# Weights over 128 partitions, w2 in four parts, tables and images 4 and 5 on ScalarE's queue

## What was changed

Both weight tensors are laid out anew. The 784 pixels of a quarter were seven chunks of 112; they become one chunk of 16 and six of 128. The 196 hidden units were two halves of 98; they become 128 and 68. w1 comes in two DMAs (128 partitions, and a rest of 16), w2 in one of 128 partitions and two small ones (64 and 4) for each half of the pixels, and the second layer waits for each of the four parts by itself. The tables are issued by ScalarE at its start, and the loads of images 4 and 5 by ScalarE from its task list.

```diff
-CHUNK = 112
-CHUNKS = QUARTER // CHUNK
-HALF_HIDDEN = HIDDEN // 2
+CHUNK = P
+CHUNKS = -(-QUARTER // CHUNK)
+REST = QUARTER - (CHUNKS - 1) * CHUNK
+REST_HIDDEN = HIDDEN - P
+EVEN = 64
...
-        w2_sb = sb("w2_sb", [HALF_HIDDEN, 2, PIXELS])
+        w2_sb = sb("w2_sb", [P, 2, 2, QUARTERS, PIECE])
...
@@ block.sync
-            sp.dma_start(consts[:], table).then_inc(const_in, 16)
-            sp.dma_start(count_consts[:], count_table).then_inc(const_in, 16)
             load(0, 0)
             load(0, 1)
             load(1, 0)
             load(1, 1)
-            sp.dma_start(w1_sb[0:CHUNK], w1).then_inc(w1_in, 16)
-            sp.dma_start(w2_sb[:], w2).then_inc(w2_in, 16)
-            for n in range(2, SLOTS):
+            sp.dma_start(w1_sb[:, QUARTERS:, :], w1).then_inc(w1_in, 16)
+            sp.dma_start(w1_sb[0:REST, 0:QUARTERS, :], w1_rest).then_inc(w1_in, 16)
+            for half in range(2):
+                sp.dma_start(w2_sb[:, 0, half], w2[half]).then_inc(w2_in[2 * half], 16)
+                sp.dma_start(w2_sb[0:EVEN, 1, half], w2_rest[half, 0:EVEN]).then_inc(w2_in[2 * half + 1], 16)
+                sp.dma_start(w2_sb[EVEN:REST_HIDDEN, 1, half], w2_rest[half, EVEN:REST_HIDDEN]).then_inc(w2_in[2 * half + 1], 16)
+            for n in range(2, 4):
                 load(n, 0)
                 load(n, 1)
...
@@ block.tensor, first layer
-                    last = t.matmul(parts_ps[32 * q:32 * q + 32, :], pixels[:, 2 * c:2 * c + 32],
-                                    w1_sb[0:CHUNK, c, :], start=k == 0, stop=k == CHUNKS - 1)
+                    last = t.matmul(parts_ps[32 * q:32 * q + 32, :], pixels[0:m, 2 * c:2 * c + 32],
+                                    w1_sb[0:m, c, :], start=k == 0, stop=k == CHUNKS - 1)
...
@@ block.tensor, second layer
+                for c in range(first, end):
                     if pair == 0:
-                        pe.wait_ge(w2_in, 16)
-                for c in range(first, end):
+                        pe.wait_ge(w2_in[c], 32 if c % 2 else 16)
...
@@ block.scalar
+            act.dma_start(consts[:], table).then_inc(const_in, 16)
+            act.dma_start(count_consts[:], count_table).then_inc(const_in, 16)
             sc.preload_act_table(ACT.Sigmoid)
             last_unread = []
+
+            def load(n):
+                for h in range(2):
+                    cols = slice(h * CUT, (h + 1) * CUT)
+                    act.dma_start(xs[:, n % SLOTS, :, cols], x_v[n, :, :, cols]).then_inc(loaded[n % SLOTS][h], 16)
...
-                 (Q, 2, 3, 6), (R, 3, 0), (Q, 2, 6, 7), (U0, 3), (Q, 2, 7, 8), (Q, 3, 0, 1), (V, 2), (Q, 3, 1, 3),
+                 (Q, 2, 3, 6), (R, 3, 0), (I, 4), (Q, 2, 6, 7), (U0, 3), (Q, 2, 7, 8), (Q, 3, 0, 1), (V, 2), (Q, 3, 1, 3),
...
-                 (R, 4, 0), (V, 3), (R, 4, 1), (U0, 4), (Q, 4, 0, 2), (K, 3), (C, 4), (Q, 4, 2, 5), (A, 1), (U, 4),
+                 (R, 4, 0), (I, 5), (V, 3), (R, 4, 1), (U0, 4), (Q, 4, 0, 2), (K, 3), (C, 4), (Q, 4, 2, 5), (A, 1), (U, 4),
```

More of the change, by code:

```diff
@@ L68, in constants, with gate_kernel @@
     return table, np.concatenate([halves, wide_range, turns.view(np.uint16)], 1)
-def gate_kernel(nc, x, w1, w2, table, count_table, out):
+def gate_kernel(nc, x, w1, w1_rest, w2, w2_rest, table, count_table, out):
     images = x.shape[0]
@@ L93, in gate_kernel @@
         pixels = sb("pixels", [CHUNK, 2 * CHUNKS * QUARTERS + 30])
-        hidden = sb("hidden", [HALF_HIDDEN, 2, 3 * ROWS])
+        hidden = sb("hidden", [P, 2, 3 * ROWS])
         gates = sb("gates", [P, PIECE])
@@ L155, in gate_kernel @@
         net_ps = net_bank[:, 0:PIECE]
-        hidden_ps = net_bank[0:HALF_HIDDEN, PIECE:PIECE + 2 * ROWS]
+        hidden_ps = net_bank[:, PIECE:PIECE + 2 * ROWS]
         mean_ps, mean8_ps, var_ps = stat_bank[:, 0:1], stat_bank[:, 1:2], stat_bank[:, 2:2 + PARTS]
-        pixel_ps = stat_bank[0:CHUNK, 16:16 + CHUNKS * QUARTERS]
+        pixel_ps = stat_bank[:, 16:16 + CHUNKS * QUARTERS]
         parts_ps = net_bank[:, 0:HIDDEN]
@@ L163, in gate_kernel @@
         w1_in = sem("w1_in")
-        w2_in = sem("w2_in")
+        w2_in = [sem(f"w2_in_{i}") for i in range(4)]
         loaded = [[sem(f"loaded_{i}_{h}") for h in range(2)] for i in range(SLOTS)]
@@ L373, in to_pixels @@
                 for k in range(first, end):
-                    last = t.matmul(pixel_ps[:, k * QUARTERS:(k + 1) * QUARTERS],
-                                    group_sums[:, k * CHUNK:(k + 1) * CHUNK], coef,
+                    lo, m = (REST + (k - 1) * CHUNK, CHUNK) if k else (0, REST)
+                    last = t.matmul(pixel_ps[0:m, k * QUARTERS:(k + 1) * QUARTERS],
+                                    group_sums[:, lo:lo + m], coef,
                                     start=False, stop=k == CHUNKS - 1)
@@ L385, in first_layer @@
                         pe.wait_ge(pad_made, 2)
-                        pe.wait_ge(w1_in, 16)
+                        pe.wait_ge(w1_in, 32)
                     else:
@@ L395, in first_layer_of @@
             def first_layer_of(k):
+                m = CHUNK if k else REST
                 for q in range(QUARTERS):
                     c = k * QUARTERS + q
-                    last = t.matmul(parts_ps[32 * q:32 * q + 32, :], pixels[:, 2 * c:2 * c + 32],
-                                    w1_sb[0:CHUNK, c, :], start=k == 0, stop=k == CHUNKS - 1)
+                    last = t.matmul(parts_ps[32 * q:32 * q + 32, :], pixels[0:m, 2 * c:2 * c + 32],
+                                    w1_sb[0:m, c, :], start=k == 0, stop=k == CHUNKS - 1)
                 return last
@@ L406, in hidden_units @@
                     last = t.matmul(hidden_ps[:, ROWS * u:ROWS * u + ROWS],
-                                    parts_sb[:, u * HALF_HIDDEN:(u + 1) * HALF_HIDDEN],
+                                    parts_sb[:, 0:P] if u else parts_sb[:, REST_HIDDEN:HIDDEN],
                                     row_to_rows[:, 0:2].unsqueeze(1).to_broadcast([P, COPIES, 2]),
@@ L425, in second_layer_of @@
                 window = ROWS * (1 - half)
+                m = REST_HIDDEN if u else P
                 for q in range(QUARTERS):
-                    lo = (2 * q + half) * PIECE
-                    last = t.matmul(net_ps[32 * q:32 * q + 32, :], hidden[:, u, window:window + 2 * ROWS],
-                                    w2_sb[:, u, lo:lo + PIECE], start=c == 0, stop=c == 3)
+                    last = t.matmul(net_ps[32 * q:32 * q + 32, :], hidden[0:m, u, window:window + 2 * ROWS],
+                                    w2_sb[0:m, u, half, q, :], start=c == 0, stop=c == 3)
                 return last
@@ L637, in _ @@
             R, U0, U, C, Q, V, K = sum_rows, keep_pilot, keep_means, keep_sums, square, variance_of, keep_pixels
-            A, E, Z, D, G = parts, relu, sigmoid, split, copy_spread
+            A, E, Z, D, G, I = parts, relu, sigmoid, split, copy_spread, load
             run([(R, 0, 1), (C, 0), (U, 0), (V, 0), (K, 0), (R, 1, 1), (C, 1), (U, 1), (V, 1), (K, 1), (A, 0),
                  (E, 0), (Z, 0), (D, 0, 0), (D, 0, 1), (R, 2, 0), (U0, 2), (Q, 2, 0, 3), (R, 2, 1), (C, 2), (U, 2),
-                 (Q, 2, 3, 6), (R, 3, 0), (Q, 2, 6, 7), (U0, 3), (Q, 2, 7, 8), (Q, 3, 0, 1), (V, 2), (Q, 3, 1, 3),
+                 (Q, 2, 3, 6), (R, 3, 0), (I, 4), (Q, 2, 6, 7), (U0, 3), (Q, 2, 7, 8), (Q, 3, 0, 1), (V, 2), (Q, 3, 1, 3),
                  (R, 3, 1), (Q, 3, 3, 4), (C, 3), (K, 2), (G, 0, 2), (U, 3), (Q, 3, 4, 6), (G, 0, 4), (Q, 3, 6, 8),
-                 (R, 4, 0), (V, 3), (R, 4, 1), (U0, 4), (Q, 4, 0, 2), (K, 3), (C, 4), (Q, 4, 2, 5), (A, 1), (U, 4),
+                 (R, 4, 0), (I, 5), (V, 3), (R, 4, 1), (U0, 4), (Q, 4, 0, 2), (K, 3), (C, 4), (Q, 4, 2, 5), (A, 1), (U, 4),
                  (Q, 4, 5, 6), (E, 1), (Q, 4, 6, 7), (R, 5, 0), (Q, 4, 7, 8), (Z, 1), (V, 4), (D, 1, 0), (U0, 5),
@@ L827 @@
     from concourse.bass_utils import run_bass_kernel_spmd
-    w1 = np.asarray(L0_conv_W1).reshape(HIDDEN, 2, QUARTERS, PIECE).transpose(0, 2, 1, 3)
-    w1 = w1.reshape(HIDDEN, QUARTERS, CHUNKS, CHUNK).transpose(3, 2, 1, 0)
-    w1 = np.ascontiguousarray(w1.reshape(CHUNK, CHUNKS * QUARTERS, HIDDEN))
-    w2 = np.asarray(L0_conv_W2).T.reshape(2, HALF_HIDDEN, PIXELS).transpose(1, 0, 2)
-    w2 = np.ascontiguousarray(w2)
+    w1 = np.asarray(L0_conv_W1).reshape(HIDDEN, 2, QUARTERS, PIECE).transpose(2, 1, 3, 0)
+    w1 = w1.reshape(QUARTERS, QUARTER, HIDDEN)
+    w1, w1_rest = w1[:, REST:], w1[:, :REST]
+    w1 = w1.reshape(QUARTERS, CHUNKS - 1, CHUNK, HIDDEN).transpose(2, 1, 0, 3)
+    w1 = np.ascontiguousarray(w1.reshape(CHUNK, (CHUNKS - 1) * QUARTERS, HIDDEN))
+    w1_rest = np.ascontiguousarray(w1_rest.transpose(1, 0, 2))
+    w2 = np.asarray(L0_conv_W2).T.reshape(HIDDEN, QUARTERS, 2, PIECE).transpose(2, 0, 1, 3)
+    w2, w2_rest = np.ascontiguousarray(w2[:, REST_HIDDEN:]), np.ascontiguousarray(w2[:, :REST_HIDDEN])
     table, count_table = constants()
@@ L838 @@
     images = x.shape[0] // CORES
```

(3 more changed lines are left out.)

## The program it belongs to

```python
# x: 64 x 256 x 56 x 56 f32, W1: 196 x 3136, W2: 3136 x 196
def gn(v):                        # 32 groups of 8 channels, no scale or bias
    g = v.reshape(B, 32, 8, 56, 56)
    return ((g - mean(g)) / sqrt(var(g) + 1e-5)).reshape(v.shape)

y = mean(gn(x), axis=1).reshape(b, 3136)
y = relu(y @ W1.T)                # 196 hidden units
y = sigmoid(y @ W2.T)             # 3136 gates
idx = argsort(abs(y), axis=1)[:, :1568]
y[rows, idx] = 0                  # the lower half of the gates is cleared
out = x + y.reshape(b, 1, 56, 56) # the same for all 256 channels
```

## Where the time went without the edit

| What | Value |
|---|---|
| time, median of 3 runs | 205.28 us (205.0 to 205.28) |
| profiled execution, slowest core | 203.2 us span (8 cores: 197.3 to 203.2) |
| busy: PE, DVE, ACT, POOL | 141.8, 119.8, 88.1, 57.0 us |
| DMA moved | 56.72 MB, mean 279 GB/s |
| share of the chain that ended last: DMA w_sb<-w | 23% |
| w1 and w2, each | one DMA of 2401 KB |
| issue of the first store, of image 6's load, of image 7's load | 82.07, 94.80, 115.51 us |

### Profiler output for the unedited kernel

How to read it: one execution, slowest core, us unless ns; L and a number is a source line. 1 busy time by engine, 2 the same in 40 slices (tenths; PEclk the granted TensorE clock), 3 DMA queues, 4 the chain that set the end, 5 groups by cost and what they waited for, 6 DMA issues and landing times.

```text
span 203.2 us, 3356 instructions; the slowest of 8 cores (197.3 to 203.2 us)
## 1 busy us (share of the span) xinstructions
PE 141.8 (70%) x1251; PEld 62.4 (31%) x1251; DVE 119.8 (59%) x328; ACT 88.1 (43%) x225; POOL 57.0 (28%) x58
## 2 busy tenths in 40 slices
PE   0789869480889869999999899979889501127300
PEld 0223425350323316265352744235453100001000
DVE  0078854000046693894187477799788899889500
ACT  2003021010048995997899868589502620002100
POOL 0000101000030040720130203793206999009920
PEclk9979999878599995797999759999999955555555
DMA  5999999998999999996999989999703783708996
GB/s 99 316 309 327 338 220 219 222 227 180 403 303 307 338 335 324 355 404 217 258 319 396 270 214 336 409 347 345 296 0 133 294 363 163 316 0 299 364 356 248
DMA packets 12785, 56.72 MB, mean 279 GB/s; under 512 B 782, under 2 KB 2318, under 8 KB 12558
## 3 DMA queue, kind: packets, MB, share of 16 engines
q1 hardware_dynamic: 12768, 56.49, 85.1%
HBM read 30.80 MB, written 25.69 MB: 278 GB/s over the span
## 4 chain that ended last, share of the span: by engine, by line
PE 28%; DMA 23%; DVE 17%; ACT 15%; POOL 6%; issue 3%; SPq 2%; POOLq 1%; ACTq 0%; DVEq 0%
DMA w_sb<-w 23%; ACT marks L571 11%; PE net_bank L428 7%; PE sums_ps L325 5%; PE spread_ps L459 5%; DVE marks L786 4%; DVE small L788 4%; PE net_bank L399 4%; POOL xs L693 4%; DVE xs L729 3%; PE stat_bank L374 3%; ACT marks L533 2%; SPq L248 1%; POOL small L669 1%; DVE small L797 1%
## 5 line engine op out<-in xcount | busy, mean ns | idle before, releaser
L571 ACT ACTIVATE marks<-xs,small 128x784 uint8<-128x784 f32 x48 | 45.6, 950 | 1.3
L786 DVE TENSOR_SCALAR_CACHE_REDUCE marks<-gates,small 128x392 uint8<-128x392 f32 x40 | 24.8, 621 | 33.2 <-ACT gates L608 31.9
L729 DVE TENSOR_TENSOR xs<-xs,spread_ps 128x784 f32<-128x784 f32 x42 | 38.4, 966 | 8.2 <-PE spread_ps L459 8.0
L325 PE MATMUL sums_ps<-xs,consts 128*32 128x392 f32 x256 | 28.5, 540 | 4.8 <-DMA xs<-x 4.8
L471 PE MATMUL spread_ps<-count_consts 128*128 128x512 f16 x88 | 25.7, 425 | 4.7 <-DMA count_consts<-count_table 4.7
L693 POOL TENSOR_TENSOR xs<-xs,w_sb 128x784 f32<-128x784 f32 x14 | 25.4, 1841 | 11.4 <-ACT w_sb L629 11.4
L459 PE MATMUL spread_ps<-masks,count_consts 128*128 128x392 bf16 x64 | 21.3, 404 | 8.5 <-DVE masks L818 4.2
L740 DVE BATCH_NORM_STATS2 masks<-xs 128x6 f32<-128x392 f32 x32 | 15.4, 554 | 15.2 <-DMA xs<-x 15.2
L693 POOL TENSOR_TENSOR xs<-xs,gate_copy 128x784 f32<-128x784 f32 x8 | 14.9, 1864 | 25.5 <-ACT gate_copy L629 25.5
L428 PE MATMUL net_bank<-w_sb,hidden 98*32 98x392 f32 x128 | 14.9, 583 | 6.7 <-DMA w_sb<-w 6.7
L629 ACT COPY w_sb<-spread_ps 128x392 f32<-128x392 f32 x14 | 6.4, 490 | 28.9 <-PE spread_ps L459 28.9
(11 more groups left out here) (67 smaller groups left out, 144.9 us busy)
## 6 DMA issues: line engine op xcount, KB each, us to landing
xs<-x SPq DMA_DIRECT2D x16, 1568.0 KB, 28.2
out<-xs SPq DMA_DIRECT2D x18, 784.0 KB, 8.4
out<-xs SPq DMA_DIRECT2D x5, 1568.0 KB, 6.0
w_sb<-w SPq DMA_DIRECT2D x2, 2401.0 KB, 34.3
out<-xs SPq DMA_DIRECT2D x5, 392.0 KB, 3.5
out<-xs SPq DMA_DIRECT2D x1, 1176.0 KB, 6.5
consts<-table SPq DMA_DIRECT2D x1, 99.5 KB, 1.9
count_consts<-count_table SPq DMA_DIRECT2D x1, 89.5 KB, 3.5
```

Source lines behind the costliest of these rows:

```text
L325: last = t.matmul(sums_ps[32 * q:32 * q + 32, b, 0:PIECE], channel_to_rows, xs[:, n % SLOTS, t2, lo:lo + PIECE], start=t2 == 0, stop=t2 == 1)
L571: sc.activation(unread, xs[:, n % SLOTS, t2, lo:lo + CUT // 2], ACT.Square, bias=minus_shift[n % 2], accum_out=squares[n % 2][:, j:j + 1]) ...
L729: v.tensor_tensor(values, values, gate, ALU.add).then_inc(added, 1)
L786: v.tensor_scalar(ties, gate, value, None, ALU.is_lt, ALU.add, accum_out=below).then_inc(counted, 1)
```

## Timing with the edit

The edit cost 3.8% of the run time.

The changed kernel takes 213.96 us (median; 212.32 to 215.94) against 205.14 us before: 1.0379 times as long, 95% interval 1.0314 to 1.0445. It is slower, where the prediction said 198.3 us and faster. Some executions of every kernel fall into a slower state of the chip, and the ratios and intervals here leave these out, so they are not quite the quotients of the medians.

What follows compares the result with a forecast made beforehand. The arrival of the weights was taken to bound the start. 9.5 us gained there, less 2.5 lost to image 5's late load and ScalarE's issues, made about 7 net: 198.3 us, range 193 to 204.

Steps and rivals of the forecast that it cites:

- The weights limit the start, and a layout over 128 partitions brings them sooner: Start of the kernel: last weight near 40 us instead of 51.65, at 310 GB/s; gates 8 to 11 us earlier.
- This gain reaches the end nearly whole (9.5 us): After the start: later schedule is the same work, shifted, so 9.5 us gained, less 2.5 lost, about 7 net.
- Image 2 follows, just in time: After the first two images: image 2 follows within 10 us, just in time for the earlier gates.
- The late issue of image 5 costs about 2.5 us with the issues on ScalarE: Image 5's load, issued during pair 0's stores: a wait of some microseconds; with ScalarE's added issues, 2.5 us lost.
- The strongest way to slower: Weight rate stays near 219 GB/s whatever the layout, and image 5 comes 5 us late: 210 us; slower given 0.13.
- The tables on the other queue change about 1 us at most: Start of the kernel: issuing the tables on the other queue changes about 1 us at most.
- Four issues add 3 us to ScalarE's chain: ScalarE's own chain: four load issues, at SyncE's 0.6 to 1.07 us each, add about 3 us.

## Looking back

### Why the prediction was wrong

The main cause of the outcome is the hour and the queue of two loads. With images 4 and 5 put back behind image 3 on SyncE's queue and all else kept, the kernel took 200.64 us instead of 213.96; the kernel before, given nothing but those late loads, took 221.45 us instead of 205.54. They cost 13.3 us in the new layout and 15.9 us in the old one. The rest of the change gives 4.9 us (205.54 to 200.64 us; 3 to 7 by the interval), of which the weight layout by itself gave 2.6 (202.96 us) and the rest is not told from noise.

**The weights limit the start, and a layout over 128 partitions brings them sooner: right.** The DMA engines moved 292 GB/s in 25 to 39 us instead of 221 (over eight cores 272 to 292 instead of 221 to 262), and 283 instead of 226 from there to 45.87 us. Pair 0's gates came at 47.26 us instead of 57.05, 9.8 us earlier, within the 8 to 11 us forecast. The first layer began at 36.07 us, and the parts of w2 released the second at 43.97 and 45.87 us, where w1 near 36 and w2 near 42 to 45 us were forecast. That the weights merely stood further ahead in the queue is ruled out on the cores shown: worked out from the windows, both kernels had moved about 13 MB (12.8 and 13.0) when the last weights released TensorE. Which part of the layout does it, more partitions or shorter rows, was not tried.

**This gain reaches the end nearly whole (9.5 us): too large.** With the loads put back on SyncE's queue, pair 0's gates were 8.5 us earlier than before (48.53 against 57.05), pair 1's 6.5 us (93.33 against 99.88), and the span 5.1 us (198.1 against 203.2). Image 2's first row sum was only 6.5 us earlier (53.56 against 60.07 us), so 2.0 of the 8.5 had been given back there: its matmuls took 2.84 us for 16 at granted clock 0.50 (half of full speed, 1.2 of 2.4 GHz), against 1.52 us for the same 16 at 1.00 before. The medians of eight cores say the same of the size: 10.0 us earlier at pair 0's gates, 7.2 at pair 1's, 5.6 at the end. "Image 2 follows, just in time" held, as TensorE waited for it at most 1.8 us on any core of this kernel or the changed one; the next limit is image 3, for which the changed kernel's slowest core waited 3.04 us. How the rest is given back is not shown.

**The late issue of image 5 costs about 2.5 us with the issues on ScalarE: this is the step that failed, and it turned the sign.** The mechanism was named and its size was not worked out from its own numbers. The prediction had image 5 issued 11.75 us before its use and about 20 us for its arrival beside the stores. The difference is 8 us; the text called it "some microseconds" and put 2.5 into the sum. The trace shows 15.4 us from issue to release for the first half (78.52 to 93.89 us) and 24.9 us for the second (79.09 to 104.02 us). TensorE's two waits for image 5 add up to 5.6 us on that core and to 3.8 to 7.0 us over the eight, so they are about half of the 13.3 us at most; how the rest divides among the following is not shown. Three things were left out:

- The engines ran dry. SyncE's queue had nothing but a rest of image 3 from 60 us on (share 0.18 in 60 to 64 us), and image 4 was asked for at 63.39 us, as ScalarE's list has that issue behind a row sum that itself waited for image 3. In 60 to 64 us the engines moved 71 GB/s and in 64 to 70 us 193 GB/s, against 329 and 321 with the loads put back: (329 - 71) x 4 + (321 - 193) x 6 is 1.8 MB, or 5.6 us at 321 GB/s. That is the slowest core; the others moved 83 to 210 GB/s in 60 to 64 us, against 314 to 342 with the loads put back.
- The two queues shared the engines without regard to need. In the 25 us of image 5's second half, from its issue to the release of TensorE (79 to 104 us), the trace counts the two queues (packets, MB, share of 16 engines), q10 being ScalarE's:

```profile
q1 hardware_dynamic: 1026, 4.02, 56.9%
q10 hardware_dynamic: 544, 3.21, 42.0%
```

  And from 84 to 99 us alone:

```profile
q10 hardware_dynamic: 462, 2.80, 61.4%
q1 hardware_dynamic: 458, 1.76, 36.7%
```

  More than half went to stores and to image 6, which was not yet wanted. Image 5, asked for at 78.52 us, had moved 6 packets by 84 us on this core; why it began so late is not shown. The Trainium skill, "DMA: Bandwidth & Descriptors", section "Queues, rings and completion order", says that each DMA engine takes turns between the queues that have work for it, a packet at a time. From 84 to 99 us the trace agrees: 462 and 458 packets (over eight cores 351 to 467 of ScalarE's queue and 446 to 494 of SyncE's). The turns were even in packets and not in bytes, as the stores' packets were the smaller (1.76 MB in 458, against 2.80 MB in 462).
- TensorE's list is in order. The wait for image 5 held up pair 1's second layer, whose 32 matmuls took 4.35 us in a stretch of granted clock 0.50 (95 to 100 us, behind the 3.59 us wait), against 2.82 us before, and pair 1's ten rounds of counting, which began at 106.16 us instead of 101.19. In 104 to 110 us the clock was 0.51 again. With the loads put back neither the waits nor the 4.35 us are there, and the stretch between the gates of pairs 0 and 1 is 9.2 us shorter (medians of eight cores, 43.9 against 53.1), the one up to pair 2's 2.5 us (30.6 against 33.1).

**The strongest way to slower was said to be "the weight rate stays low, and image 5 comes 5 us late", 210 us.** Half of it was needed: the weights came as forecast and the kernel still took 213.96 us. A load late by itself should have been the rival.

**The tables on the other queue change about 1 us at most: left open.** They released TensorE 5.7 us later (10.43 against 4.75 us), and pair 0's gates still came within the forecast. With the tables back on SyncE's queue beside the loads, the kernel took 202.96 us against 200.64 with them on ScalarE's, and the times overlap.

**Four issues add 3 us to ScalarE's chain: hardly.** They took 0.55 to 0.81 us each on its sequencer, overlapping what the engine computed; ScalarE stood idle 0.72 us behind the first two and 0.88 us behind the next, the latter by the trace for TensorE.

**Later issue against second queue.** With image 5 issued right behind image 4, still on ScalarE's queue, the kernel took 204.97 us, no longer distinguishable from before: 9.0 us of the 13.3 come from image 5's hour alone. With both loads issued near 51 and 56 us on that queue the engines never ran dry and the kernel took 209.11 us, because image 3 then shared the engines with image 4 and was waited for 4.49 and 2.73 us. From 56 to 66 us the two queues moved 268 and 272 packets on the slowest core, one for one, so image 3, needed first, got half; all eight cores waited for its second half, 2.27 to 5.83 us, and with the loads on SyncE's queue none over 1.1 us. What is left of the loss at 204.97 us (4.3 us) is not divided further; its trace shows both a dry stretch of 36 GB/s in 60 to 64 us and granted clock 0.50 in 70 to 80 us.

### What to carry to other kernels

Where transfers limit a stretch, one queue filled far ahead in the order of need is both the prefetch and the priority list: a load tied to a point in a compute engine's list starts only when that engine gets there, which is after it has itself waited for data. When a load's issue is moved, write down for it issue, bytes in flight beside it, rate and first use; if it lands after its first use, that gap is a term of the sum, and what stands behind the wait in each engine's list comes on top. And a gain in a start-up stage should be carried to the end through the next stage's own limits: here 8.5 us at the first gates were 5.1 us at the end, with the loads on their old queue.

### What the runs showed of the hardware

- The same bytes of weights moved slowly or fast by how they were laid out, at the same busy share of the DMA engines: 221 GB/s at 1.02 with rows on 112 and 98 partitions, 292 GB/s at 0.99 with rows on 128 and w2 in parts (25 to 39 us; over eight cores 221 to 262 and 272 to 292). Partitions and row length changed together. A full DMA row of a profile is no proof that bytes move at the full rate; the GB/s line has to be read beside it.
- Moving two loads to another issuing engine at an earlier hour made the kernel slower (209.11 us) than leaving them in the first queue (200.64 us), although the DMA engines were full in both (share 1.01 in 60 to 64 us). The Trainium skill, "DMA: Bandwidth & Descriptors", section "Issuing engines are not separate DMA queues", says that transfers started from different engines run on the same 16 DMA engines and interleave; the run with two queues agrees, and shows that interleaving has a price where the order matters.
- On the slowest cores two queues with work were served one packet for one packet: 462 and 458 packets in 84 to 99 us of the changed kernel, 272 and 268 in 56 to 66 us with both loads issued early. On other cores it was less even, 351 against 494 and 298 against 235 at the ends. Loads with large packets beside stores with small ones so got more of the bytes (2.80 against 1.76 MB).
- The small tables, issued at 0.74 us on ScalarE's queue beside the first images, released TensorE at 10.43 us; ahead of the images on SyncE's queue they did so at 3.27 us (weight layout alone) to 4.7 us (before).
